# A CIN tower with an MLP on one core: the order of SyncE's first issues, of W1's low parts and of zA's top products

**Profiler page.** One profiled execution on the slowest core, in us unless ns is written; L12 is line 12 of the kernel. 1 busy time (PEld: TensorE's weight loads), 2 busy tenths in 40 slices (PEclk: granted clock), 3 DMA queues, 4 the chain that ended last, 5 costly groups with the idle time before them and its releaser, 6 DMA issues.

```text
span 1042.3 us, 16824 instructions
## 1 busy us (share of the span) xinstructions
PE 1003.1 (96%) x3582; PEld 676.2 (65%) x3582; DVE 931.4 (89%) x755; ACT 910.2 (87%) x2642; POOL 893.5 (86%) x514
## 2 busy tenths in 40 slices
PE   3589999999999999999999999999999999999998
PEld 2255766766676676667666666766666676667673
DVE  4489999999999999999999999999999999999870
ACT  2469999999999999999999999999999999999872
POOL 5098999999999999999999999999999999987880
PEclk8699999999999999999999999999999999999999
DMA  7898998787889888788987878898887889887610
GB/s 222 234 323 305 317 320 301 270 280 266 290 300 318 293 279 284 263 286 298 319 293 282 276 258 297 300 321 299 273 286 256 294 293 321 300 290 252 192 45 1
DMA packets 101715, 283.96 MB, mean 272 GB/s; under 512 B 16497, under 2 KB 33649, under 8 KB 85186
## 3 DMA queue, kind: packets, MB, share of 16 engines
q1 hardware_dynamic: 96642, 279.53, 77.9%
q0 software_dynamic: 4096, 4.20, 2.0%
q10 hardware_dynamic: 960, 0.03, 0.1%
HBM read 241.77 MB, written 8.39 MB: 240 GB/s over the span
## 4 chain that ended last, share of the span: by engine, by line
PE 90%; POOL 2%; DMA 2%; DVE 2%; issue 2%; SPq 1%; ACT 1%; POOLq 0%; ACTq 0%; DVEq 0%
PE out L655 58%; PE out L616 19%; PE out L633 10%; POOL z_lo L346 2%; PE out L622 1%; SPq L250 1%; DMA s<-x_dram 1%; PE f L677 1%; DVE z L532 1%; DMA z4p<-x_dram 0%; ACT junk L415 0%; DMA emb<-in_tables,idx 0%; POOL emb L326 0%; SPq L235 0%; DVE z L545 0%
## 5 line engine op out<-in xcount | busy, mean ns | idle before, releaser
L346 POOL TENSOR_TENSOR z_lo<-z,z_hi 128x1024 fp32r<-128x1024 f32 x320 | 760.5, 2405 | 87.3 <-ACT z_hi L427 86.3
L532 DVE TENSOR_TENSOR z<-s,f 128x2048 f32<-128x2048 f32 (+1 forms) x192 | 369.9, 1926 | 1.0
L427 ACT ACTIVATE z_hi<-z 128x2048 fp32r<-128x2048 f32 (+1 forms) x192 | 318.9, 1661 | 47.9 <-DVE z L532 47.6
L655 PE MATMUL out<-z_hi,w_hi 128*128 128x512 f32 x896 | 356.1, 397 | 3.3 <-POOL z_lo L346 3.3
L655 PE MATMUL out<-z_lo,w_hi 128*128 128x512 f32 x896 | 354.5, 396 | 0.0
L655 PE MATMUL out<-z_hi,w_lo 128*128 128x512 f32 x896 | 354.2, 395 | 0.0
L616 PE MATMUL out<-z,w0x 128*128 128x512 f32 x512 | 237.2, 607 | 19.7 <-ACT junk L408 12.6
L655 PEld LDWEIGHTS out<-z_hi,w_hi 128*128 128x128 f32 x896 | 168.6, 188 | 58.1 <-issue 15.3
L655 PEld LDWEIGHTS out<-z_hi,w_lo 128*128 128x128 f32 x896 | 168.5, 188 | 41.2 <-issue 0.7
L655 PEld LDWEIGHTS out<-z_lo,w_hi 128*128 128x128 f32 x896 | 168.4, 188 | 40.7
L545 DVE TENSOR_TENSOR z<-s,f 128x1024 f32<-128x1024 f32 x128 | 154.1, 1219 | 39.3 <-PE out L616 26.9
(11 more groups left out here) (67 smaller groups left out, 449.9 us busy)
## 6 DMA issues: line engine op xcount, KB each, us to landing
s<-x_dram SPq DMA_DIRECT2D x128, 1024.0 KB, 8.1
s<-x_dram SPq DMA_DIRECT2D x128, 512.0 KB, 5.9
hid<-hid SPq DMA_DIRECT2D x128, 256.0 KB, 6.1
x<-x_dram SPq DMA_DIRECT2D x64, 256.0 KB, 4.1
x_dram<-emb SPq DMA_DIRECT2D x64, 128.0 KB, 5.9
x4p<-x_dram SPq DMA_DIRECT2D x128, 64.0 KB
z4p<-x_dram SPq DMA_DIRECT2D x128, 64.0 KB
emb<-in_tables,idx_now POOLq DMA_INDIRECT x120, 5.5
```

The costliest lines, as they stand in the source:

```text
L346: nc.gpsimd.tensor_tensor(z1_lo[:, s, :, :], z1[:, k, :, :], z1_hi[:, s, :, :].bitcast(F32), ALU.subtract).then_inc(lo_pool_done, 1)
L427: nc.scalar.activation(z1_hi[:, a:a + n, :, :], z1[:, k:k + n, :, :], ACT.Copy).then_inc(hi_pool_done, 1)
L532: nc.vector.tensor_tensor(dst, s1[:, mt % 2, j:j + n, :].unsqueeze(2).broadcast_to([P, n, 2, N]), f1[:, :, :].unsqueeze(1).broadcast_to([P ...
L655: last = nc.tensor.matmul(out1[:, model % 2, :], w[:, s, h, :], z[:, s, h, :], start=False, stop=(j == C1 - 1 and h == 1 and n == 2))
```

**Starting point.**

- time, median of 3 runs: 1045.38 us (1043.53 to 1046.03)
- the profiled execution: its time, its span: 1044.16 us, 1042.3 us
- PE busy: 1003.1 us (96%)
- DVE busy: 931.4 us (89%)
- ACT busy: 910.2 us (87%)
- POOL busy: 893.5 us (86%)

**Reference program.**

```python
def _cin_layer(h, x0, W, b):
    z = jnp.einsum('bhd,bmd->bhmd', h, x0).reshape(bsz, H * M, d)
    out = jnp.einsum('bcd,oc->bod', z, W) + b[None, :, None]
    return jax.nn.relu(out)
...
e = jnp.stack([tbl_0[ids[:, 0]], ..., tbl_31[ids[:, 31]]], axis=1)   # 512 x 32 x 64
out0 = _cin_layer(e, e, W0, b0)                                        # 128 rows out
direct1 = _cin_layer(out0[:, :64, :], e, W1, b1)                       # 128 rows out
z = jnp.sum(jnp.concatenate([out0[:, 64:, :], direct1], axis=1), axis=-1)
h = jnp.concatenate([z, dense_ctx], axis=1)
h = jnp.maximum(h @ W_top1 + b_top1, 0.0)
h = jnp.maximum(h @ W_top2 + b_top2, 0.0)
y = h @ W_top3
```

**Change tried.** Three orders change and no work is added or removed. SyncE's steps 0 to 2 lose their special cases: from step 1 on they follow the loop's order (store, load0, load1, copies, pair), so in step 1 `load0` of tile 2 and `load1` of tile 0 stand ahead of the copies of tile 0's `hid`, and the pair of tile 2 stands last. The store of tile 3 stands behind `load0` of tile 1. VectorE makes W1's low parts and copies the dense rows to zA behind tile 0's first products instead of ahead of them. TensorE makes the four products of zA with W_top1 (`top_of_zA`) behind the last split product of the last tile instead of ahead of the last slot.

```diff
--- before.py
+++ after.py
@@ -272,23 +272,10 @@
             load0(0, 0)
             load_pair(0, 0)
             store(2, 2)
-            store(3, 3)
-            load0(1, 1)
 
             def body(i, model):
                 if model == 0:
-                    return
-                if model == 1:
-                    copies(0, 0)
-                    load0(2, 2)
-                    load_pair(2, 2)
-                    load1(0, 0)
-                    return
-                if model == 2:
-                    copies(1, 1)
-                    load0(3, 3)
-                    load1(1, 1)
-                    store(4, 4)
+                    load0(1, 1)
                     return
                 if model + 2 < TILES:
                     store(i + 2, model + 2)
@@ -500,14 +487,15 @@
                     last = nc.vector.tensor_tensor(w04s[:, v, h, v, :, 1], ws[:, :], ws_hi[:, :].bitcast(F32), ALU.subtract)
             last.then_inc(w0s_done, 1)
 
-            for j in range(NE, C1):
-                dve.wait_ge(w_hi_done, 4 + j // 2 * 2)
-                src = w_of(j).rearrange("p (c n) -> p c n", n=P)
-                nc.vector.tensor_tensor(w1_lo[:, j - NE, :, :], src, w1_hi[:, j - NE, :, :].bitcast(F32),
-                                        ALU.subtract).then_inc(w_lo_done, 1)
-            dve.wait_ge(dense_t_done, 1)
-            dve.wait_ge(zeroed, 2)
-            nc.vector.tensor_copy(zA[0:ND, :], zv[0:ND, 1, :]).then_inc(dense_done, 1)
+            def weights_low():
+                for j in range(NE, C1):
+                    dve.wait_ge(w_hi_done, 4 + j // 2 * 2)
+                    src = w_of(j).rearrange("p (c n) -> p c n", n=P)
+                    nc.vector.tensor_tensor(w1_lo[:, j - NE, :, :], src, w1_hi[:, j - NE, :, :].bitcast(F32),
+                                            ALU.subtract).then_inc(w_lo_done, 1)
+                dve.wait_ge(dense_t_done, 1)
+                dve.wait_ge(zeroed, 2)
+                nc.vector.tensor_copy(zA[0:ND, :], zv[0:ND, 1, :]).then_inc(dense_done, 1)
 
             def low(t, v):
                 dve.wait_ge(hi_vec_done, NV * t + v + 1)
@@ -544,6 +532,8 @@
                             dve.wait_ge(prod0_done, 3 * (i - 1) + k + 1)
                         nc.vector.tensor_tensor(z0[:, k, :, :], s0[:, buf, 2 * k:2 * k + 2, :],
                                                 f0[:, :].unsqueeze(1).broadcast_to([P, 2, N]), ALU.mult).then_inc(mult0_done, 1)
+                if model == 0:
+                    weights_low()
                 if mt >= 1:
                     low(t - 1, 1)
 
@@ -643,8 +633,6 @@
             def split1(t, model):
                 for j in range(NE, C1):
                     s = j - NE
-                    if model == TILES - 1 and j == C1 - 1:
-                        top_of_zA()
                     if j in VEC_SLOTS:
                         pe.wait_ge(lo_vec_done, NV * t + VEC_SLOTS.index(j) + 1)
                     else:
@@ -668,6 +656,7 @@
 
             steps(pe, body)
 
+            top_of_zA()
             pe.wait_ge(sum1_done, TILES)
             for k in range(K1):
                 nc.tensor.matmul(mlp1[k], wtB[:, k * P:(k + 1) * P], zB[:, :], start=False, stop=True).then_inc(m1_done, 1)
```

**Effect.** New time over old: 0.9882, so faster.

The changed kernel takes 1033.31 us as a median (1032.67 to 1034.23), beside 1045.7 us (1043.53 to 1047.77) for the kernel before on the same chip: a ratio of 0.9882, 95% interval 0.9861 to 0.9904, which is 12.3 us less (10.0 to 14.5). The profiled execution took 1033.57 us with a span of 1031.7 us, 10.6 us less than the span before. The prediction was 1038.8 us, 1035.5 to 1042.0.

What follows compares the result with a forecast made beforehand. The prediction took TensorE to bound the steady part, leaving gains only at the ends: 4 us at the start plus 2.6 us at the end, from 1045.4 to 1038.8 us, range 1035.5 to 1042.0 us.

Steps and rivals of the forecast that it cites:

- TensorE is the limit, so that time is won only at the two ends.: Steady part: TensorE busy 9 tenths or more of almost every slice from the fourth on; only start and end count.
- The last sums run beside zA's top products, which saves 2.6 us.: End: 1.41 + 3.44 us instead of 3.44 + 1.41 + 2.49 plus small waits, about 2.6 us less.
- The start gains 4 us, as the pair lands 3.2 us earlier, VectorE gains up to 5 us, and GpSimd and TensorE follow.: Start: pair near 39.5 us, s rows before it; ScalarE's chain gains 3.2 us, VectorE's up to 5; 4 us taken.
- W1's low parts cost nothing and bring little.: Start, VectorE: free, as it then waits for the pair; tile 0's products maybe slightly sooner, but the pair sets its end.
- The early 2 MB hold up the copies and the pair by some 5 us.: Start, strongest way to not faster: early s rows eat the start's gain and half the end's, about 1044 us; same 0.09.

**Why the prediction was wrong in size and right in direction.**

The time fell by 12.3 us (10.0 to 14.5) where 6.6 were predicted. The main cause is SyncE's order of issues in the first steps: alone it took 6.4 us off (4.1 to 8.7). The largest piece of it that a run shows is the store of tile 4: moved alone ahead of step 2's other issues, with the rest as before, it took 3.5 us off (2.2 to 5.0). In the order of before it stands behind 3.25 MB of loads, and the loads of tile 4 wait for it until 59.55 us. The move of zA's top products took 3.8 us off alone (2.4 to 5.1), and SyncE's order and this move together, without the move of W1's low parts, 10.5 us (8.9 to 12.1).

- *TensorE is the limit, so that time is won only at the two ends.* Right. The changed kernel has TensorE full from its third slice on, and of the 10.6 us between the two profiles 6.04 exist by tile 5's first products (99.88 us before, 93.84 after) and the rest arises behind the start of the last tile; between these it stays as it is.
- *The last sums run beside zA's top products, which saves 2.6 us.* The mechanism is right: the gap in TensorE's chain went, and the last split slot had its low parts in time. Alone the move measured 3.8 us, with 2.6 inside the interval. The estimate took the products behind the wait at their full speed. Before, they took 2.07 and 1.55 us instead of 0.86 in the profiled execution, at a granted clock of 0.51 to 0.64 after the idle wait, which is 1.6 us more that the move can give back; but of four profiled executions with that wait (the kernel before, and those in which only SyncE's order, only its steps 0 and 1, or only tile 4's store was changed) only two had the low clock. How much of the 3.8 us this is on a median stays open: with three extra products that kept TensorE busy during the wait the kernel took 0.9 us less, with an interval (2.7 less to 0.8 more) that holds both 1.9 us and nothing.
- *The start gains 4 us, as the pair lands 3.2 us earlier, VectorE gains up to 5 us, and GpSimd and TensorE follow.* This is the step that failed. The term prices the start by the first tile alone and puts nothing for the wait ahead of the third tile, although that wait stands in the trace of before. For the first tile it was nearly right: the pair landed 1.9 us earlier, VectorE's first product came 5.2 us earlier, GpSimd's first low part 3.83 us, and TensorE's first products of tile 3 3.80 us. But I followed the change to the first tile and no further, and this gain does not last by itself: with only the order of steps 0 and 1 changed, GpSimd's first low part came 3.42 us earlier, and the kernel was 0.9 us faster (0.4 slower to 2.2 faster), because GpSimd then waited 7.70 us instead of 3.63 ahead of the third tile. On TensorE the stretch from tile 3's first products to tile 5's shows it: it took 36.87 us in that kernel, 32.61 in the kernel before and 30.37 in the changed one. The stall goes with one line: with tile 4's store moved ahead of step 2's other issues, and nothing else changed, the loads of tile 4 were issued at 50.49 instead of 59.55, the third tile's wait fell to 0.18 us, that stretch took 30.38 us and the kernel was 3.5 us faster (2.2 to 5.0). The early s rows without the new order of step 2 are worth 0.9 us; with it they give 6.4. That order also issues tile 3's loads and tile 1's s rows before tile 1's hid is there, and what this adds to the early store no run shows. That the first tile's gain reached the end was luck as far as the prediction goes: it hangs on a second effect of the same diff, which the prediction did not see.
- *W1's low parts cost nothing and bring little.* Nothing that can be told from the times: with them put back into the order of before, the kernel took 1033.96 us instead of 1033.31, 10.5 us less than the kernel before (8.9 to 12.1) instead of 12.3 (10.0 to 14.5). The reason given was not right, though. VectorE does not wait for the pair there: in the changed kernel ScalarE is done with the pair at 23.25, and VectorE, which still has the low parts and the copy to zA to do, takes it at 24.20. Tile 0's first products started 2.4 us earlier (17.13 instead of 19.57), and its hid came out only 0.3 us earlier (27.01 instead of 27.33).
- *The early 2 MB hold up the copies and the pair by some 5 us.* For the copies this came nearly true: those of tile 0's hid landed at 38.69, where before they had landed by 34.34 at the latest, and VectorE's first product of layer 1 then waited for them and not for the s rows. The pair was held up less: it came 1.9 us earlier instead of 3.2, with two of its eight issues taking 1.06 and 1.67 us instead of 0.59. It did not eat the gain, as VectorE had waited for the s rows until 44.94 before, longer than for either.

The traces show how late a small store can be. In the kernel before, a 128 KB store took 2.0 us from issue to landing at the very start, with no loads ahead of it, a median of 5.9 over the whole kernel, and a median of 9.2 in the stretch from 40 to 62 us, with the loads of 3.25 MB issued just ahead of it on the same queue. The Trainium skill says on its page "DMA: Bandwidth & Descriptors", in the section on queues, rings and completion order, that all transfers of SyncE lie on one row of rings and that each DMA engine takes a ring's descriptors in order, though a later one may finish its write first. The trace is in keeping with this; no run here tells the order in the ring from a mere sharing of busy DMA engines.

**What to carry to other kernels.**

In a pipelined start, follow a change to an issue order through as many tiles as the ring of buffers is deep, and ask at each tile which wait ends last: a gain at the first tile is lost at the next stall that has its own cause (3.42 us earlier at the first tile, 0.9 us at the end). A small store on which later loads depend belongs ahead of large loads in the same queue, even if nothing seems to need it yet (3.5 us here for one moved line). At the end of a kernel, work that needs no last result belongs into the wait for it, not ahead of it.

**What the runs showed of the hardware.**

TensorE's granted clock can fall after a short idle wait, and does not always. After 2.6 us without work, the kernel before had 0.51 in the next 2 us and 0.64 in the 2 us after that:

```profile
1023.50:1026.00 2.50, 0.00 (x0) 0.00 (x0) 0.00 (x0) 2.43 (x16) 0.00 (x0) 1.00 0.01 3
1026.00:1028.00 2.00, 1.90 (x3) 0.87 (x4) 0.00 (x0) 0.04 (x1) 0.00 (x0) 0.51 0.04 8
1028.00:1030.00 2.00, 2.00 (x5) 0.84 (x4) 0.00 (x0) 0.93 (x2) 0.00 (x0) 0.64 0.00 0
```

(stretch, length, then busy time of PE, PEld, DVE, ACT and POOL, the granted clock, the DMA share and GB/s), and the kernel with SyncE's order changed alone, after the same wait, had 1.00:

```profile
1016.90:1019.50 2.60, 0.04 (x1) 0.00 (x0) 0.00 (x0) 2.46 (x16) 0.00 (x0) 1.00 0.01 3
1019.50:1021.50 2.00, 1.93 (x5) 0.97 (x6) 0.00 (x0) 0.71 (x2) 0.00 (x0) 1.00 0.05 8
```

0.51 is the level of 1.2 GHz and 1.00 that of 2.4 GHz. At this wait the kernel with only SyncE's steps 0 and 1 changed also fell (to 0.62 and then 0.53), the one with only tile 4's store moved did not. The fall is not bound to the end: in the kernel with steps 0 and 1 changed it came behind 2.94 us of waiting at 82.14 (the next eight records of products took 5.25 us instead of 3.59), in the one with three extra products behind 2.56 us at 88.53 (the next four took 3.62 instead of 1.98), both times to 0.50. The Trainium skill, on its page "TensorE: Matmul & The Clock Gate" in the part on the clock gate, says that the throttled state is the default and that activity releases it. The runs agree: in the kernel before, the clock was at 1.00 again from 1030 us on, with TensorE busy.
